# The store of a phase's last slot goes to ScalarE's queue and ahead of the next phase's rows, and the last slot's attention stage goes between two transposes

## The chip, the cores and the metric

The kernel runs on 1 core of a Trainium2 chip. The metric is the device time of one execution in microseconds (us). Three runs of the kernel before are shown, and their median counts.

## What is computed

The input `x` is 16 sequences of 256 tokens with 128 features. With `xn` the layer norm of `x`, the output is `x + attention(xn) + experts(xn)`.

```
energy = norm(xn); topk_idx = top_k(energy, 27)      # per sequence
q from the 27 tokens; k, v from all 256; 16 heads; softmax; out projection
result = mean of the sequence, with the 27 tokens' rows replaced

for l in range(4):                                    # experts, 4 layers
    route each token to 2 of 4 experts (softmax, top 2, weights to sum 1)
    h = gelu((norm(x) * g + b) @ w1 + b1);  y = h @ w2 + b2
    x = sum over its 2 experts of weight * (x + y)
```

The work of the experts depends on the data: which rows go to which expert is known only when a layer's input is known.

## The kernel before

The 4,096 tokens are 32 tiles of 128. Layer 0 of the experts is computed densely, all four experts for all tokens, in 8 steps up to about 300 us of the span. The other three layers are sparse. They are done in 6 **phases** (phase 0 to phase 5), each for one half of the tokens (16 tiles) and one layer: phases 0, 2, 4 take one half, phases 1, 3, 5 the other. A phase has 19 **slots** (`NS = 19`), and a slot is 256 rows of one expert. `g` counts slots from 0 to 113, and `k = g % 19` is the slot's place in its phase.

What a slot `s` takes, and who does it:

- **SyncE** (SP) reads the slot's entry in a table (`fetch`, L497), loads the two weight parts if the expert is a new one (`load_wb1`, L506, 514 KB; `load_wb2`, L515, 320 KB), loads the 256 rows (`load_xs`, L526, 128 KB, from `xs_d`) and stores the 256 result rows (`store_y`, L534, 128 KB, to `ys_d`). All this is one queue in program order. `load_xs` of the first slot of a phase waits until all rows of that phase are scattered, and everything behind it in the queue waits with it.
- **TensorE** (PE) transposes the rows (`transposes`, L1727; in some slots two tiles of `state` beside them, L1734), multiplies them by `w1` (`slot_hidden`, 12 matmuls, L1746 to L1748) and the result by `w2` (`slot_outputs`, 8 matmuls in the program, which the trace shows as 16, L1762).
- **ScalarE** (ACT) copies the transposed rows to `xT_hi` (`keep_tx`, L651) and applies the gelu (`gelu`, L644). `hid` has two buffers, and so have the banks: `slot_hidden` of a slot waits for the gelu of the slot ahead of it.
- **VectorE** (DVE) makes `xT_lo` (`keep_lo`, L1262) and adds the bias to the outputs (`keep_y`, L1274). `keep_lo` of a slot waits for `keep_tx`, and the transposes of the slot behind it wait for `keep_lo`.

Between phases the rows go round a **loop**. In phase `p`, **GpSimd** (POOL) gathers the outputs of phase `p-1` for its half (`gather_all`, 32 indirect DMAs, L808; it starts once all stores of phase `p-1` have landed). VectorE adds them into `state` (`r_combine`, L1137, two tiles in each of the slots `k` = 1 to 8), routes the tokens for the half's next layer, and makes the indexes (`r_index`, for the first group of tiles in slot 8, for the others in slots 11 and 13). GpSimd then scatters the normalised rows to `xs_d` (`scatter_group`, 32 indirect DMAs, L816) for phase `p+1`. So `p+1` can't start before the scatters of phase `p` have landed. After phase 5 a last `gather_all` with its combines ends the kernel.

The **attention** is spread over the slots by hand: each sequence takes a cycle of 6 slots, and `attend(g)` does the stages that fall on `g % 6` on each engine. Stages that matter below: on TensorE `row_first` (L1780, L1783) and `row_scores` (L1816) at 0, and at 0 of a later cycle `spread_results` (L1850); on VectorE `maxima` (L1320, two reductions) at 1 and `rank_tokens` at 2; on ScalarE `exponentials` (L673) at 1, with a table load ahead of it and one behind it for the gelu (L595). The last slot of a phase is `g` = 18, 37, 56, 75, 94 and 113, with `g % 6` = 0, 1, 2, 3, 4 and 5.

The order at the end of a phase, in words. SyncE, in the iteration `k = 17`: store of slot 16, weights, then the rows of slots 0 and 1 of the next phase. In `k = 18`: store of slot 17, weights, rows of slot 2. In `k = 0`: the store of slot 18. TensorE, in `k = 17`: outputs of slot 17, attention, transposes of the next slot 0; in `k = 18`: outputs of slot 18, attention, transposes of slot 1, hidden of slot 0. VectorE takes `keep_y` of slot 18 in the iteration `k = 0`. The iterations of all engines are counted alike, and `B1` to `B5` below are the five places where phase 0 gives way to phase 1, and so on to phase 5.

## Time and profile before

| | |
|---|---|
| median of 3 runs | 1006.21 us (1001.86 to 1006.94) |
| profiled execution | 1004.69 us |
| its span | 1003.0 us |
| PE busy | 824.2 us (82%) |
| DVE busy | 680.0 us (68%) |
| ACT busy | 441.1 us (44%) |
| POOL busy | 436.5 us (44%) |
| mean granted clock of PE | 0.923 |

The span is what the engines' records cover; the execution's own time is 1.7 us longer, and the profiled execution lies between the fastest run and the median. Busy shares are averages over the dense steps, the six phases and the last gathers, and say little about any one of these. The profile names a line of the kernel by L and its number, a tile by its name without its buffer number.

### The profile page before, as it was taken

The numbers are of one execution on the slowest core, as the hardware profiler recorded it, in microseconds if no ns is written. First come the engines' busy times: TensorE is split into PE (matmuls) and PEld (weight loads), VectorE is DVE, ScalarE is ACT, GpSimd is POOL, SyncE is SP. The second block draws the span as 40 slices with busy tenths as digits, with TensorE's granted clock in tenths as the row PEclk, the third lists the DMA queues.
The fourth block names the chain that finished last, engine by engine and source line by source line (L and its number), as shares of the span: only waits on it lengthen the run. The fifth ranks groups of instructions, "written<-read, shape, count | busy, mean of one in ns | idle before, by whom it ended". The sixth has DMA issues, their size and how long they took to land.

```text
span 1003.0 us, 19990 instructions
## 1 busy us (share of the span) xinstructions
PE 824.2 (82%) x6331; PEld 755.6 (75%) x6331; DVE 680.0 (68%) x2803; ACT 441.1 (44%) x1091; POOL 436.5 (44%) x469
## 2 busy tenths in 40 slices
PE   4999998978894998888986999898878899788900
PEld 1859987867784998788986888787868789777900
DVE  6847888957962588487876788678776797343322
ACT  3424452432321555355554646554653555453500
POOL 4100111250240046266673757376753757274065
PEclk9999998989985999889999999999998999999955
DMA  9995011101013525364443555444734643477222
GB/s 270 412 394 146 1 43 42 57 30 43 34 73 111 166 79 154 103 171 114 143 147 91 156 151 179 127 117 142 214 113 136 191 147 104 135 214 211 70 60 76
DMA packets 117689, 134.56 MB, mean 134 GB/s; under 512 B 14560, under 2 KB 89424, under 8 KB 117584
## 3 DMA queue, kind: packets, MB, share of 16 engines
q1 hardware_dynamic: 104056, 107.01, 34.5%
q0 software_dynamic: 12288, 25.19, 8.5%
q10 hardware_dynamic: 1240, 1.08, 0.4%
q8 instruction: 51, 0.84, 0.4%
q14 instruction: 54, 0.44, 0.2%
HBM read 136.49 MB, written 58.74 MB: 195 GB/s over the span
## 4 chain that ended last, share of the span: by engine, by line
PE 44%; DVE 16%; DMA 12%; POOL 10%; ACT 8%; issue 7%; SPq 3%; DVEq 0%; POOLq 0%; ACTq 0%
PE bank L1762 9%; PE bank L1636 8%; DMA xs<-xs_d 5%; POOL w L808 5%; POOL xs_d L816 5%; PE bank L1746 3%; DMA w<-ys_d,idx 3%; ACT hid L644 3%; PE bank L1748 3%; PE bank L1747 3%; PE bank L1727 2%; PE bank L1625 2%; PE bank L1626 2%; PE bank L1627 2%; PE bank L1642 2%
## 5 line engine op out<-in xcount | busy, mean ns | idle before, releaser
L808 POOL DMA_INDIRECT w<-ys_d,idx x192 | 184.2, 959 | 183.6 <-DMA ys_d<-ysb 127.8
L1762 PE MATMUL bank<-wb,hid 128*128 128x128 f32 x1824 | 237.8, 287 | 0.0
L816 POOL DMA_INDIRECT xs_d<-xh,idx x192 | 189.4, 987 | 111.2 <-issue 52.2
L1762 PEld LDWEIGHTS bank<-wb,hid 128*128 128x128 f32 x1824 | 228.5, 204 | 0.2 <-issue 0.2
L644 ACT ACTIVATE hid<-bank,wb 128x256 f32<-128x256 f32 x456 | 180.1, 486 | 10.8 <-PE bank L1748 10.7
L1746 PE MATMUL bank<-xT_hi,wb 128*128 128x256 f32 x456 | 141.5, 310 | 27.9 <-ACT hid L644 18.0
L651 ACT CAST xT_hi<-bank 128x256 fp32r<-128x256 f32 x114 | 42.1, 370 | 260.6 <-PE bank L1727 174.8
L626 ACT ACTIVATE hid<-bank,bias 128x512 f32<-128x512 f32 x128 | 85.7, 688 | 119.6 <-PE bank L1627 119.0
L1262 DVE TENSOR_TENSOR xT_lo<-bank,xT_hi 128x256 fp32r<-128x256 f32 x114 | 47.9, 421 | 125.3 <-ACT xT_hi L651 99.1
L1748 PE MATMUL bank<-xT_lo,wb 128*128 128x256 f32 x456 | 131.2, 288 | 0.0
L1747 PE MATMUL bank<-xT_hi,wb 128*128 128x256 f32 x456 | 130.9, 287 | 0.0
L1636 PE MATMUL bank<-w,hid 128*128 128x128 f32 x1024 | 126.5, 286 | 0.0
L1636 PEld LDWEIGHTS bank<-w,hid 128*128 128x128 f32 x1024 | 124.3, 202 | 1.2
L1746 PEld LDWEIGHTS bank<-xT_hi,wb 128*128 128x128 f32 x456 | 89.0, 195 | 40.4 <-issue 36.3
L1137 DVE SCALAR_TENSOR_TENSOR state<-w,cw,state 128x128 f32<-128x128 f32 x192 | 61.0, 348 | 66.9 <-DMA w<-ys_d,idx 65.2
L1727 PE MATMUL bank<-ident,xs 128*128 128x128 f32 x228 | 47.0, 291 | 57.5 <-DMA xs<-xs_d 57.4
L1747 PEld LDWEIGHTS bank<-xT_hi,wb 128*128 128x128 f32 x456 | 89.3, 196 | 0.0
L1748 PEld LDWEIGHTS bank<-xT_lo,wb 128*128 128x128 f32 x456 | 89.3, 196 | 0.0
L1727 PEld LDWEIGHTS bank<-ident,xs 128*128 128x128 f32 x228 | 27.8, 147 | 62.8 <-issue 62.6
L1274 DVE TENSOR_TENSOR ysb<-bank,wb 128x256 f32<-128x256 f32 x114 | 47.5, 416 | 23.9 <-PE bank L1762 20.1
L1625 PE MATMUL bank<-xT_hi,w_hi 128*128 128x512 f32 x128 | 55.1, 431 | 3.8 <-ACT hid L626 3.8
L1626 PE MATMUL bank<-xT_lo,w_hi 128*128 128x512 f32 x128 | 52.0, 406 | 0.0
(274 smaller groups left out, 1357.3 us busy)
## 6 DMA issues: line engine op xcount, KB each, us to landing
wb<-pk_d SPq DMA_DIRECT2D x114, 514.0 KB
wb<-pk_d SPq DMA_DIRECT2D x114, 320.0 KB
xs<-xs_d SPq DMA_DIRECT2D x114, 128.0 KB
ys_d<-ysb SPq DMA_DIRECT2D x114, 128.0 KB
xs_d<-xs SPq DMA_DIRECT2D x2, 4608.0 KB, 27.5
ys_d<-xs SPq DMA_DIRECT2D x2, 4608.0 KB, 35.1
pk_d<-wb SPq DMA_DIRECT2D x12, 512.0 KB, 3.2
raw<-in_L_ffn_w SPq DMA_DIRECT2D x4, 1024.0 KB, 8.0
```

The source lines that it names most:

```text
L626: A.activation(hid[e % 2][:, f, :], h_ps[e][f][:], ACT.Gelu, bias=bias1[:, e, f:f + 1]).then_inc(act_h[f], 1)
L644: ins = A.activation(hid[s % 2][:, f, 0:W], hid_ps[i][:, (f % 2) * W:(f % 2 + 1) * W], ACT.Gelu, bias=wb1[s % 2][:, 2 * F + f:2 * F + f + ...
L808: G.indirect_dma_start(out=gy[:, t % RING, k], out_offset=None, in_=ys_d[r % 2][:, :], in_offset=bass.IndirectOffsetOnAxis(ap=idx[r % 2][: ...
L816: G.indirect_dma_start(out=xs_d[r % 2][:, :], out_offset=bass.IndirectOffsetOnAxis(ap=idx[r % 2][:, k, t:t + 1], axis=0), in_=xh[:, t], in ...
L1625: T.matmul(h_ps[e][f][:], hi, xT_hi[n % 2][:], start=True, stop=False)
L1626: T.matmul(h_ps[e][f][:], hi, xT_lo[n % 2][:], start=False, stop=False)
L1636: ins = T.matmul(y_ps[e % 2][:, t * D:(t + 1) * D], hid[e % 2][:, f, t * P:(t + 1) * P], w2[:, e, f], start=(f == 0), stop=(f == FC - 1))
L1727: ins = T.transpose(tx_ps[:, c * W + t * P:c * W + (t + 1) * P], xs[:, s % 3, t], ident[:])
L1746: T.matmul(o, hi, xT_hi[s % 2][:, 0:W], start=True, stop=False)
L1747: T.matmul(o, lo, xT_hi[s % 2][:, 0:W], start=False, stop=False)
L1748: ins = T.matmul(o, hi, xT_lo[s % 2][:, 0:W], start=False, stop=True)
L1762: ins = T.matmul(y[:, t * D:(t + 1) * D], hid[s % 2][:, f, t * P:(t + 1) * P], wb2[s % 2][:, f * D:(f + 1) * D], start=(f == 0), stop=(f = ...
```

## The change

The store of a phase's last slot is issued by ScalarE in the iteration `k = 18`, not by SyncE in the next one. Its row in the table is read to a register of ScalarE in the iteration `k = 15`. VectorE takes `keep_y` of slot 18 in the iteration 18 as well, behind that of slot 17. SyncE issues the rows of the next slots 0, 1 and 2 together in `k = 18`, behind the store of slot 17 and the `w2` part of slot 0. On TensorE the outputs of slot 18 stand ahead of the transposes of the next slot 0, and the attention stage of slot 18 stands between the transposes of slots 0 and 1. ScalarE follows: store, `keep_tx` of slot 0, attention stage, `keep_tx` of slot 1, gelu of slot 0.

```diff
@@ SyncE
                 if g > 0:
-                    store_y(g - 1)
+                    if k > 0:
+                        store_y(g - 1)
+                    else:
+                        entries.pop(g - 1)
                     if g + 1 <= LAST:
                         load_wb2(g + 1)
                 if g + 3 <= LAST:
+                    if k == NS - 1:
+
+                        load_xs(g + 1)
+                        load_xs(g + 2)
                     if k < NS - 3 or k == NS - 1:
                         load_xs(g + 3)
                     load_wb1(g + 3)
-                    if k == NS - 2:
-
-                        load_xs(g + 2)
-                        load_xs(g + 3)
...
-            store_y(LAST)
@@ ScalarE
+            def fetch_row(s):
+
+                p, k = divmod(s, NS)
+                act.wait_ge(dve_tab, p + 1)
+                return nc.values_load_multi_w_load_instructions(
+                    tab[p % 2][0:1, k, 0:1], engines=(mybir.EngineType.Activation,), min_val=0, max_val=ROWS - W,
+                    skip_runtime_bounds_check_because="the counts of a half's tokens bound its table")[1][0]
+
+            def store_y(s, row):
+
+                p = s // NS
+                act.wait_ge(dve_ys, s + 1)
+                act.dma_start(ys_d[p % 2][bass.ds(row, W), :].rearrange("(t p) h -> p t h", p=P),
+                              ysb[:, s % 3]).then_inc(st_y[s % 3], 16)
...
-                if g + 2 <= LAST and k != NS - 2:
+                if g + 2 <= LAST and k < NS - 2:
                     keep_tx(g + 2)
-                if g < LAST:
+                if k < NS - 1:
                     gelu(g + 1)
+                if k == NS - 4:
+                    last_row = fetch_row(g + 3)
+                if k == NS - 1:
+                    store_y(g, last_row)
+                if k == NS - 1 and g < LAST:
+                    keep_tx(g + 1)
                 attend(g)
-                if g + 2 <= LAST and k == NS - 2:
+                if k == NS - 1 and g < LAST:
                     keep_tx(g + 2)
+                    gelu(g + 1)
@@ VectorE
-                if g > 0:
+                if k > 0:
                     keep_y(g - 1)
-                if g < LAST and k == NS - 1:
+                if k == NS - 1:
+                    keep_y(g)
+                if k == NS - 1 and g < LAST:
                     keep_lo(g + 1, 0)
                 attend(g)
...
-            keep_y(LAST)
@@ TensorE
                 slot_outputs(g)
-                if k < NS - 2:
-                    attend(g)
-
-                if k >= NS - 2:
-                    attend(g)
-                    if g + 2 <= LAST:
-                        transposes(g + 2)
                 if k == NS - 1 and g < LAST:
+                    transposes(g + 1)
+                attend(g)
+                if k == NS - 1 and g < LAST:
+                    transposes(g + 2)
                     slot_hidden(g + 1)
```

**SyncE at B1.** The rows stand in the order of its queue; `xs` is the load of rows, `ys_d` the store, `wb` a weight part, and the first row here follows the weights of iteration `k = 17`. Before:

```order
L526 ISA
L526 DMA xs<-xs_d 128x2x128
L526 ISA
L526 DMA xs<-xs_d 128x2x128
L497 TENSOR_LOAD tab x2
L534 DMA ys_d<-ysb 128x2x128
L515 ISA
L515 DMA wb_1<-pk_d 128x640
```

Now:

```order
L497 TENSOR_LOAD tab x2
L534 DMA ys_d<-ysb 128x2x128
L515 ISA
L515 DMA wb_1<-pk_d 128x640
L526 ISA
L526 DMA xs<-xs_d 128x2x128
L526 ISA
L526 DMA xs<-xs_d 128x2x128
L526 ISA
L526 DMA xs<-xs_d 128x2x128
```

The store of slot 17 and the `w2` part for the next slot 0 moved ahead of the three loads of rows, the first of which waits for the scatters.

**TensorE at B2** (`g` = 36 and 37), from the outputs of slot 17 on. L1762 is the outputs (L1787 in the changed file), L1727 the transposes (now L1752), L1816 (now L1841) the scores of the attention, L1746 (now L1771) the first matmul of a hidden. Before:

```order
L1762 MATMUL bank<-wb_0,hid 128x128 x8
L1780 MATMUL bank<-ident,norm 128x128 x2
L1783 MATMUL bank<-ident,xn_all 128x128 x2
L1816 MATMUL bank<-raw 108x256 x4
L1727 MATMUL bank<-ident,xs 128x128 x2
L1762 MATMUL bank<-wb_1,hid 128x128 x8
L1727 MATMUL bank<-ident,xs 128x128 x2
L1746 MATMUL bank<-xT_hi,wb_0 128x256
```

Now:

```order
L1787 MATMUL bank<-wb_0,hid 128x128 x8
L1805 MATMUL bank<-ident,norm 128x128 x2
L1808 MATMUL bank<-ident,xn_all 128x128 x2
L1841 MATMUL bank<-raw 108x256 x4
L1787 MATMUL bank<-wb_1,hid 128x128 x8
L1752 MATMUL bank<-ident,xs 128x128 x4
L1771 MATMUL bank<-xT_hi,wb_0 128x256
```

The outputs of slot 18 moved ahead of both transposes; at this boundary TensorE has no attention stage in slot 18, so the transposes follow each other.

**ScalarE at B2**, from the gelu of slot 18 on (`hid` is the gelu's output, `xT_hi` a `keep_tx`, the table loads and the four activations on `raw` are the exponentials). Before:

```order
L644 ACTIVATE hid<-bank,wb_1 128x256 x4
L659 COPY raw<-bank 128x256
L651 CAST xT_hi<-bank 128x256 x2
L644 ACTIVATE hid<-bank,wb_0 128x256 x4
L673 ACT_TABLE_LOAD
L673 ACTIVATE raw<-bank,raw 108x256 x4
L595 ACT_TABLE_LOAD
L595 ACTIVATE warm<-ones 128x1
L651 CAST xT_hi<-bank 128x256
```

Now:

```order
L646 ACTIVATE hid<-bank,wb_1 128x256 x4
L661 COPY raw<-bank 128x256
L724 ISA
L724 DMA ys_d<-ysb 128x2x128
L653 CAST xT_hi<-bank 128x256
L675 ACT_TABLE_LOAD
L675 ACTIVATE raw<-bank,raw 108x256 x4
L597 ACT_TABLE_LOAD
L597 ACTIVATE warm<-ones 128x1
L653 CAST xT_hi<-bank 128x256
L646 ACTIVATE hid<-bank,wb_0 128x256 x4
```

The exponentials moved from behind the gelu of the next slot 0 to between the two `keep_tx`, and the store stands ahead of both.

## Rows read from the trace of the kernel before

**Rows 1.** Page, part 4: the chain that ended last, by line.

```profile
PE bank L1762 9%; PE bank L1636 8%; DMA xs<-xs_d 5%; POOL w L808 5%; POOL xs_d L816 5%; PE bank L1746 3%; DMA w<-ys_d,idx 3%; ACT hid L644 3%; PE bank L1748 3%; PE bank L1747 3%; PE bank L1727 2%; PE bank L1625 2%; PE bank L1626 2%; PE bank L1627 2%; PE bank L1642 2%
```

**Rows 2.** Timeline of SyncE's queue at B2: start, length, engine, line, what.

```profile
527.53 0.94 SPq L526 DMA_DIRECT2D xs<-xs_d  x2
...
530.07 0.34 SPq L515 DMA_DIRECT2D wb<-pk_d  x1
...
537.50 0.40 SPq L534 DMA_DIRECT2D ys_d<-ysb  x1
```

**Rows 3.** Timeline of TensorE at B2, in brackets the idle time before and its releaser.

```profile
522.32 1.95 PE L1762 MATMUL bank<-wb,hid 128*128 128x128 f32 x16
...
529.81 0.41 PE L1727 MATMUL bank<-ident,xs 128*128 128x128 f32 x2 [4.06 <-DMA xs<-xs_d]
530.06 3.44 PE L1762 MATMUL bank<-wb,hid 128*128 128x128 f32 x16
...
535.60 0.36 PE L1746 MATMUL bank<-xT_hi,wb 128*128 128x256 f32 x1 [0.33 <-ACT hid L644]
```

**Rows 4.** Timeline of GpSimd: the first gather of phase 2 and of phase 4.

```profile
540.14 0.99 POOL L808 DMA_INDIRECT w<-ys_d,idx  x1 [15.50 <-DMA ys_d<-ysb]
...
766.73 0.99 POOL L808 DMA_INDIRECT w<-ys_d,idx  x1 [19.55 <-DMA ys_d<-ysb]
```

**Rows 5.** Timeline of GpSimd: the first and the last of phase 2's 32 scatters.

```profile
590.76 1.05 POOL L816 DMA_INDIRECT xs_d<-xh,idx  x1 [6.59 <-DVE idx L1216]
...
633.99 0.97 POOL L816 DMA_INDIRECT xs_d<-xh,idx  x1 [0.30 <-issue]
```

**Rows 6.** Waits of VectorE for gathers, phases 1 to 5, first part of each: us, times, longest.

```profile
DVE state L1137 <- DMA w<-ys_d,idx: 1.0, 2, 0.6
...
DVE state L1137 <- DMA w<-ys_d,idx: 0.2, 1, 0.2
...
DVE state L1137 <- DMA w<-ys_d,idx: 8.0, 6, 2.3
...
DVE state L1137 <- DMA w<-ys_d,idx: 4.7, 4, 2.4
...
DVE state L1137 <- DMA w<-ys_d,idx: 17.3, 9, 3.1
```

**Rows 7.** Waits of TensorE for rows, first part of phases 3, 4 and 5.

```profile
PE bank L1727 <- DMA xs<-xs_d: 7.3, 3, 4.5
...
PE bank L1727 <- DMA xs<-xs_d: 11.8, 4, 7.8
...
PE bank L1727 <- DMA xs<-xs_d: 8.5, 5, 2.3
```

**Rows 8.** Timeline of TensorE: the first transposes at B3, B4 and B5.

```profile
640.19 0.66 PE L1727 MATMUL bank<-ident,xs 128*128 128x128 f32 x2 [4.48 <-DMA xs<-xs_d]
...
753.78 0.66 PE L1727 MATMUL bank<-ident,xs 128*128 128x128 f32 x2 [7.80 <-DMA xs<-xs_d]
...
865.66 0.41 PE L1727 MATMUL bank<-ident,xs 128*128 128x128 f32 x2 [2.29 <-DMA xs<-xs_d]
```

**Rows 9.** Timeline of TensorE at B1, behind the first transposes.

```profile
414.94 1.22 PE L1850 MATMUL bank<-raw 28*128 28x128 f32 x4
416.09 3.78 PE L1762 MATMUL bank<-wb,hid 128*128 128x128 f32 x16
```

**Rows 10.** Timelines of VectorE (maxima) and ScalarE (exponentials, first and last row) at B2.

```profile
531.01 1.28 DVE L1320 TENSOR_REDUCE raw<-bank 108x2 f32<-108x512 f32 x2
...
536.20 1.28 ACT L673 ACT_TABLE_LOAD   x1
...
540.74 0.20 ACT L595 ACTIVATE warm<-ones 128x1 f32<-128x1 f32 x1
```

**Rows 11.** The chain in phase 4: a load of rows that landed late.

```profile
776.86 5.36 DMA xs<-xs_d
```

**Rows 12.** SyncE's loads of table entries to registers: shortest, median, longest ns.

```profile
L497 SPq TENSOR_LOAD <-tab x228: 269/472/1465, 303.1 to 943.2; - x114
```

## The prediction

> **What bounds the kernel now.** I read the chain of waits first. In the phases it mixes the outputs and hidden matmuls with three kinds of work of the loop between phases: the gathers with their landing (5% and 3%), the scatters (5%) and the loads of rows (5%) [rows 1]. A part of the gathers is the tail of the kernel, where nothing else runs; the change doesn't touch it. So I read each phase in two parts, with its start, its eighth slot and its end as marks.
>
> The start, at B2. SyncE issues the first rows at 527.53, as soon as the scatters have landed, and TensorE, idle for 4.06 us, transposes them at 529.81 [rows 2, 3]. Only then does it compute the outputs of slot 18, whose gelu was long done. These 16 matmuls take 3.44 us, against 1.95 us for slot 17's ahead of the idle time [rows 3]: they stand on the path of the new phase, and at a slow rate. Their store is issued at 537.50, 10.0 us behind the rows, since VectorE takes `keep_y` an iteration later and SyncE's queue holds it too; the first gather follows at 540.14, and GpSimd has idled for 15.50 us [rows 2, 4]. In phase 4 it idled for 19.55 us [rows 4].
>
> The second part, from the first index in slot 8 to the next phase. GpSimd issues 32 scatters from 590.76 to 633.99 with little idle time between them [rows 5]. That is 43 us, and TensorE still has to wait for rows at each boundary [rows 3, 8]. So the second part lasts what the scatters last, whatever TensorE does, and its start moves its end. **The change can gain only between a phase's start and its slot 8**, and what it gains there moves everything behind it. Phase 5 has no scatters; there TensorE carries a gain to the end.
>
> What bounds the first part differs by phase. Slots 1 to 8 each combine two gathered tiles, and VectorE waits for gathers for 1.0, 0.2, 8.0, 4.7 and 17.3 us in phases 1 to 5 [rows 6]. In phases 1 and 2 the gathers, late as they are, cost almost nothing: VectorE and TensorE are themselves no earlier. In phases 3 to 5 gathers are the pace.
>
> **Part A, the outputs ahead of the rows.** TensorE can compute slot 18's outputs in its idle time: 4.06 us of idle time takes 1.95 us of work, so about 2 us of idle time is left and the path loses them wholly [rows 3].
> - B1: the outputs (3.78 us) and the attention's results ahead of them (1.22 us) leave the path [rows 9]. The stage at hand is short on the other engines. **5.0 us.**
> - B2: here the exponentials come to stand on ScalarE between the two copies of transposed rows. They can't start before VectorE's maxima, 1.28 us of reductions, which in turn follow the split of slot 0's rows, and they take 4.7 us from the first table load at 536.20 to 540.94 [rows 10]. Slot 1's copy and slot 0's gelu queue behind them, then slot 1's hidden, which TensorE started at 535.60 [rows 3]. By my count: rows at 529.8, split at 531.1, maxima to 532.5, exponentials (their table load lies under the maxima) to 535.9, slot 1's copy to 536.3, first half of the gelu to 537.1. Hidden of slot 1 is then 1.5 us late instead of 3.4 us early. What was behind the exponentials before, the third copy, was late then and comes about equal. VectorE does its next attention stage and the remainders after, not during, the exponentials. Bounds are a gain of 3.4 and a loss of 4.7; I take **a loss of 1.0 us**.
> - B3 to B5: TensorE is 3.4 us earlier at most, but slot 1's hidden also needs slot 1's rows split by VectorE, behind the attention stage there (the ranks at B3, the probabilities at B4). Bounds 0 and 3.4 each; I take 1.1 each, nearer to nothing, since VectorE's stage keeps its length: **3.2 us**.
>
> Sum of A: 5.0 - 1.0 + 3.2 = **7.2 us**.
>
> **Part B, the gathers earlier.** At B2: outputs behind the scores, done by 527.7; `keep_y` to 528.1; ScalarE issues at 528.2 to 528.6; landing as now, where the gather follows the store's issue by 2.64 us (537.50 to 540.14) [rows 2, 4]. First gather at about 530.8 instead of 540.14, **9.3 us** earlier. Where the exponentials or a long idle time lie otherwise it is some 7 to 13 us. What that is worth is the wait that goes. On VectorE that is up to 8.0, 4.7 and 17.3 us [rows 6], but TensorE shows what reaches the path: it waits for rows for 7.3, 11.8 and 8.5 us [rows 7], of which 4.48, 7.80 and 2.29 us are the boundary itself [rows 8]. The rest, 2.8 + 4.0 + 6.2 = 13.0 us, are loads of rows that SyncE issued late because a store ahead of them waited for a VectorE that waited for gathers. With gathers 9 us earlier all of it should go; for phases 1 and 2 I add 0.5 of the 1.2 us. **13.5 us.** Next to be late is VectorE with its own work, and behind it the index of slot 8, for which GpSimd will wait longer than the 6.59 us it does now [rows 5]: it will have the gathers done and nothing to scatter. Bounds of B: nothing, if VectorE's own work takes over at once, and 1.2 + 8.0 + 4.7 + 9.3 = 23.2 us, if all its waits go and count.
>
> **Part C, what goes in front of the rows.** In SyncE's queue the `w2` part (320 KB), issued at 530.07 before, now goes out just ahead of the first rows, and a third load of rows with them [rows 2]. Rows landed 2.3 us from issue at B2 (527.53 to 529.81) and as late as 5.36 us where weights and gathers ran beside them [rows 3, 11]. Bounds per boundary 0 and 3.1 us. At B3 to B5 the idle time leaves the weights at least some us of their own in two of three cases, so I take 0.7 us at four boundaries: **a loss of 2.8 us**.
>
> **Costed at nothing.** ScalarE's load of a register in slot 15 takes 0.47 us by SyncE's median and 1.5 us at most [rows 12]; it lies in the part that the scatters bound. At B5, with 2.29 us of idle time the smallest, that cover is thin, and in phase 5 there is none: up to 1.5 us. ScalarE waits for `keep_y` of slot 18 with `keep_tx` of slot 0 queued behind it; the rows land later than that, so it holds up no one as long as VectorE is idle at a boundary. The last store, in front of the last gathers, changes its engine and not its place: 0.
>
> **The sum**: 7.2 + 13.5 - 2.8 = 17.9 us off the profiled execution's 1004.69 us, so 986.8 us. That execution is 1.5 us under the median of the runs and 2.8 us over the fastest; I put the median of the changed kernel at **987.5 us**.
>
> **A rule against it.** The store gets 10.0 us behind the rows now, and its own issue is 0.40 us long [rows 2]; I count on the first figure, because the queue's order and `keep_y` hold the store, not its issue. The Trainium skill, page "DMA: Bandwidth & Descriptors", section "Issuing engines are not separate DMA queues", says that DMAs begun by several engines end up on the same 16 DMA engines, so that a second issuer saves only the time to initiate a DMA. By that rule alone the store would be worth little more than its issue; what that makes of the time is rival 3.
>
> **Rivals.**
> 1. *VectorE takes over at once (0.13).* In phases 1 and 2 it waits only 1.2 us for gathers and still the phase is no shorter [rows 6]; 3 to 5 would then be like these. Against it: TensorE's 13.0 us of waits. B is nothing: 1004.69 - 4.4 = 1000.3, as a median **1001.5 us**.
> 2. *All of VectorE's waits count (0.15).* B is 23.2, C nothing: 30.4 us off, **975.5 us**. For it: with less idle time ahead, TensorE also keeps its fast rate at the boundaries, 1.5 us each (3.44 against 1.95) [rows 3].
> 3. *The store starts earlier but lands no earlier (0.07)*: it shares the DMA engines with weights, scatters and rows. B is the issue alone, 5 x 0.40 = 2.0: 6.4 us off, **999.5 us**. Against it: loads of rows at the same spot land in 2.3 us.
> 4. *Slower: the first rows land late (0.05).* Place: the loads of slots 0 to 2, with `w2` ahead of them and now gathers beside them, which start only at slot 1 today. Each of the first two loads late by 3.1 us [rows 3, 11] costs 6.2 us at five boundaries, 31 us against a gain of 20.7: **1015 us**. It decides from 4.1 us per boundary on. Against it: the DMA engines move 128 KB per load and the gathers run beside such loads through half of each phase already.
>
> **How the numbers follow.** The forecast has 0.60. The bounds of A and C spread it by some 8 us either way, and rivals 1 to 3 lie at 975.5 to 1001.5; the range **976 to 1000** leaves out about half of rivals 1 and 2 and all of rival 4, under 0.2. A measurement of this kernel tells about 0.5% (5 us) from no change, so faster is below 1001.2. Faster: 0.59 + 0.05 + 0.15 + 0.05 = 0.84. Same: 0.01 + 0.08 + 0.02 + 0.01 = 0.12. Slower: 0.04.
>
> **What the profile would show.** A right: no L1762-like group at 3 us behind the first transposes of a phase; at B2 slot 1's hidden waiting for ScalarE by 3 to 4 us. B right: the first gather within 3 to 6 us of the first rows' issue, VectorE's waits for gathers near zero in phases 3 and 4, GpSimd waiting 10 us or more for the first index. The phase from first rows to first scatter shorter by 4 to 8 us in phases 1, 3, 4, unchanged in phase 2, and the 43 us of scatters unchanged. C right: first rows landing in about 3 us. The forecast is wrong if the scatters spread out in the second part, if TensorE instead of GpSimd ends the phases, or if VectorE's waits go and the first scatter doesn't come earlier.

## The result, and the profile after

| | before | after |
|---|---|---|
| median | 1006.47 us of 20 runs (999.39 to 1011.94) | 998.52 us of 20 runs (991.64 to 1006.96) |
| ratio, 95% interval | | 0.9913 (0.989 to 0.9935) |
| profiled execution, its span | 1004.69, 1003.0 us | 994.49, 992.8 us |
| PE, DVE, ACT, POOL busy | 824.2, 680.0, 441.1, 436.5 us | 820.5, 679.9, 441.4, 435.4 us |

The change is faster by 0.9%. The ratio times 1006.5 is 8.8 us, the medians differ by 8.0 us; the forecast was 17.9 us. All differences in us below that don't name a profile are such ratios times 1006.5. One run of the changed kernel (1006.96 us) was in a slower state and is left out of the ratio, not of the median. The profiled executions differ by 10.2 us, and 4.1 of these lie ahead of the first rows of phase 1, a stretch whose end lies anywhere from 407.2 to 413.8 us in the profiles of this case. So the profiles show where time goes, and the ratios what an edit is worth.

Two tables of marks come first, since the whole case is read in them. Each column is from the timelines of one profiled execution of a kernel. T0 is the issue of a phase's first rows.

| B1 to B5, us | before | after |
|---|---|---|
| last scatter's issue to T0 | 2.9, 3.9, 3.9, 3.8, 4.4 | 4.3, 3.7, 5.1, 5.7, 5.4 |
| T0 to TensorE's first transposes | 2.1, 2.3, 2.3, 3.8, 3.3 | 3.2, 2.7, 3.1, 4.0, 3.5 |
| TensorE idle ahead of them | 3.2, 4.1, 4.5, 7.8, 2.3 | 2.7, 2.5, 4.7, 5.2, 2.1 |
| T0 to first gather | 16.6, 12.6, 12.4, 16.8, 13.5 | 5.1, 4.6, 2.0, 3.9, 5.4 |

| phases 1 to 5, us | before | after |
|---|---|---|
| T0 to first scatter | 68.4, 63.2, 63.1, 67.0 (no scatters in 5) | 65.1, 63.2, 59.8, 65.8 |
| first scatter to the next T0 | 46.9, 47.1, 49.0, 45.4 | 46.1, 48.4, 52.8, 46.5 |
| whole phase | 115.3, 110.4, 112.1, 112.4, 95.4 | 111.2, 111.6, 112.6, 112.4, 91.7 |

The gathers come 8 to 13 us sooner behind T0, as meant. The first parts (T0 to the first scatter) of phases 1, 3 and 4 are shorter by 3.3, 3.3 and 1.2 us. But in phases 3 and 4 the second part (first scatter to the next T0) gives it all back, and phases 2 to 4 are no shorter than before. T0 comes later behind the last scatter at four of five boundaries, and the rows then take longer. These are the first two lines, and the change was to leave them alone.

The page after the change, chain of waits by line. The gathers that had 5% in [rows 1] (L808 there, L832 here) are gone from it; the rows still have 5%, and the outputs (L1787) moved up from 9%.

```profile
PE bank L1787 10%; PE bank L1661 8%; DMA xs<-xs_d 5%; PE bank L1771 5%; PE bank L1773 4%; PE bank L1772 4%; ACT hid L646 3%; PE bank L1752 2%; POOL xs_d L840 2%; ACT raw L675 2%; DVE rem L986 2%; PE bank L1650 2%; DMA w<-ys_d,idx 2%; PE bank L1651 2%; PE bank L1652 2%
```

Timelines of the changed kernel at B2: TensorE, ScalarE, GpSimd. They answer to [rows 2 to 5, 10].

```profile
517.46 2.05 PE L1787 MATMUL bank<-wb,hid 128*128 128x128 f32 x16
522.01 0.41 PE L1752 MATMUL bank<-ident,xs 128*128 128x128 f32 x2 [2.50 <-DMA xs<-xs_d]
...
529.52 0.55 PE L1771 MATMUL bank<-xT_hi,wb 128*128 128x256 f32 x1 [3.79 <-ACT hid L646]
```

```profile
520.13 0.40 ACTq L724 DMA_DIRECT2D ys_d<-ysb  x1
...
522.85 1.28 ACT L675 ACT_TABLE_LOAD   x1
...
528.28 0.35 ACT L653 CAST xT_hi<-bank 128x256 fp32r<-128x256 f32 x1
```

```profile
523.91 0.99 POOL L832 DMA_INDIRECT w<-ys_d,idx  x1 [7.32 <-issue]
...
538.94 1.04 POOL L775 TENSOR_TENSOR root<-norm,half 128x4 f32<-128x4 f32 x1 [5.19 <-DVE norm L931]
...
582.57 1.05 POOL L840 DMA_INDIRECT xs_d<-xh,idx  x1 [9.43 <-DVE idx L1240]
```

The outputs of slot 18 (517.46) now lie in TensorE's idle time. ScalarE stores them at 520.13, and GpSimd gathers at 523.91. Then the exponentials stand between the two copies, and slot 1's hidden waits 3.79 us for ScalarE. GpSimd, with its gathers begun early, waits for VectorE instead: at the root of the norm, and 9.43 us for the first index, where it was 6.59 [rows 5].

Timeline of SyncE's queue in the changed kernel at B3 and B4, and of GpSimd's last scatter and TensorE's first transposes there. They answer to [rows 2, 8].

```profile
629.64 0.40 SPq L534 DMA_DIRECT2D ys_d<-ysb  x1
630.34 0.35 SPq L515 DMA_DIRECT2D wb<-pk_d  x1
630.92 1.49 SPq L526 DMA_DIRECT2D xs<-xs_d  x3
...
740.97 0.35 SPq L506 DMA_DIRECT2D wb<-pk_d  x1
742.22 0.40 SPq L534 DMA_DIRECT2D ys_d<-ysb  x1
742.92 0.35 SPq L515 DMA_DIRECT2D wb<-pk_d  x1
743.51 1.82 SPq L526 DMA_DIRECT2D xs<-xs_d  x3
```

```profile
625.79 0.97 POOL L840 DMA_INDIRECT xs_d<-xh,idx  x1 [0.30 <-issue]
...
737.79 0.97 POOL L840 DMA_INDIRECT xs_d<-xh,idx  x1 [0.30 <-issue]
```

```profile
634.00 0.66 PE L1752 MATMUL bank<-ident,xs 128*128 128x128 f32 x2 [4.73 <-DMA xs<-xs_d]
...
740.05 2.25 PE L1787 MATMUL bank<-wb,hid 128*128 128x128 f32 x16 [2.50 <-ACT hid L646]
747.51 0.66 PE L1752 MATMUL bank<-ident,xs 128*128 128x128 f32 x2 [5.21 <-DMA xs<-xs_d]
```

At B3 the scatters' last issue is at 625.79, and the rows go out 5.1 us later, right behind a store and a `w2` part. The chain of waits of the same execution says what held them:

```profile
627.50 0.60 DVE q L971
628.13 0.44 DVE q_hi L973
...
629.53 0.42 DVE ysb L1298
629.96 0.08 SPq L534
...
630.34 0.35 SPq L515
630.92 2.94 DMA xs<-xs_d
```

VectorE is busy with the root of the norms (L971, L973) until `keep_y` of slot 17 (L1298). SyncE's store of slot 17 waits for that, the `w2` part and the rows stand behind it in the queue, and then the rows fly 2.94 us with the weights beside them. At B4 it is another wait. ScalarE's exponentials delay the gelu of slot 18, for which the `w1` part in SyncE's queue has to wait (740.97). Behind that part stand two loads of table entries, the store of slot 17 (its `keep_y` was done at 741.44) and the `w2` part, and it is 2.54 us to the rows at 743.51. At B5 it is 2.55 us (853.31 to 855.86). SyncE's queue at B4 before the change had 0.58 us there:

```profile
749.40 0.35 SPq L506 DMA_DIRECT2D wb<-pk_d  x1
749.98 0.97 SPq L526 DMA_DIRECT2D xs<-xs_d  x2
```

At B1 and B2 the landing of the last scatters released the rows, and nothing in the queue held them. So three suspects stand ahead of the rows in SyncE's queue: the *hold* by slot 17's `keep_y` (at B3), the *issues* behind the last wait (at B3 to B5), and the *load* of 320 KB of weights with a third load of rows, in flight beside the first two. Some of the experiments below separate them.

Waits over phases 1 to 5 (405 to 945 us: us in total, times, longest), before and after:

```profile
PE bank L1727 <- DMA xs<-xs_d: 43.4, 23, 7.8
DVE state L1137 <- DMA w<-ys_d,idx: 31.1, 22, 3.1
```

```profile
PE bank L1752 <- DMA xs<-xs_d: 28.5, 20, 5.2
PE bank L1771 <- ACT hid L646: 18.2, 11, 3.8
POOL root L775 <- DVE norm L931: 19.8, 4, 6.2
```

VectorE's wait for gathers is gone altogether inside the phases. TensorE still waits 28.5 us for rows.

### The profile page after: what moved, and what is told of

The parts are those of the page before. It is cut to its first block, busy times and chain, and to the rows that moved or that the text cites. A ratio compares the mean times of both kernels' runs of the same rounds, so it can differ in the third digit from the quotient of the medians.

```text
span 992.8 us, 20004 instructions
## 1 busy us (share of the span) xinstructions
PE 820.5 (83%) x6331; PEld 750.3 (76%) x6331; DVE 679.9 (68%) x2803; ACT 441.4 (44%) x1091; POOL 435.4 (44%) x469
## 4 chain that ended last, share of the span: by engine, by line
PE 51%; DVE 18%; ACT 10%; DMA 9%; issue 6%; POOL 4%; SPq 3%; ACTq 0%; DVEq 0%; POOLq 0%
PE bank L1787 10%; PE bank L1661 8%; DMA xs<-xs_d 5%; PE bank L1771 5%; PE bank L1773 4%; PE bank L1772 4%; ACT hid L646 3%; PE bank L1752 2%; POOL xs_d L840 2%; ACT raw L675 2%; DVE rem L986 2%; PE bank L1650 2%; DMA w<-ys_d,idx 2%; PE bank L1651 2%; PE bank L1652 2%
## 5 line engine op out<-in xcount | busy, mean ns | idle before, releaser
L832 POOL DMA_INDIRECT w<-ys_d,idx x192 | 184.1, 959 | 142.7 <-DMA ys_d<-ysb 79.6
L1787 PE MATMUL bank<-wb,hid 128*128 128x128 f32 x1824 | 226.7, 278 | 2.5 <-ACT hid L646 2.5
L1787 PEld LDWEIGHTS bank<-wb,hid 128*128 128x128 f32 x1824 | 217.3, 195 | 3.3 <-issue 3.0
L1771 PE MATMUL bank<-xT_hi,wb 128*128 128x256 f32 x456 | 144.8, 317 | 32.3 <-ACT hid L646 22.5
L1772 PE MATMUL bank<-xT_hi,wb 128*128 128x256 f32 x456 | 133.6, 293 | 0.0
L1773 PE MATMUL bank<-xT_lo,wb 128*128 128x256 f32 x456 | 133.5, 293 | 0.0
L1771 PEld LDWEIGHTS bank<-xT_hi,wb 128*128 128x128 f32 x456 | 91.6, 201 | 44.9 <-issue 33.4
L1772 PEld LDWEIGHTS bank<-xT_hi,wb 128*128 128x128 f32 x456 | 92.3, 202 | 0.0
L1773 PEld LDWEIGHTS bank<-xT_lo,wb 128*128 128x128 f32 x456 | 92.1, 202 | 0.0
L1752 PE MATMUL bank<-ident,xs 128*128 128x128 f32 x228 | 47.4, 292 | 44.2 <-DMA xs<-xs_d 42.3
L1298 DVE TENSOR_TENSOR ysb<-bank,wb 128x256 f32<-128x256 f32 x114 | 47.5, 418 | 31.2 <-PE bank L1787 27.5
L1752 PEld LDWEIGHTS bank<-ident,xs 128*128 128x128 f32 x228 | 27.6, 147 | 50.2 <-issue 47.2
```

The lines of the kernel that those rows point to most:

```text
L832: G.indirect_dma_start(out=gy[:, t % RING, k], out_offset=None, in_=ys_d[r % 2][:, :], in_offset=bass.IndirectOffsetOnAxis(ap=idx[r % 2][: ...
L1752: ins = T.transpose(tx_ps[:, c * W + t * P:c * W + (t + 1) * P], xs[:, s % 3, t], ident[:])
L1771: T.matmul(o, hi, xT_hi[s % 2][:, 0:W], start=True, stop=False)
L1772: T.matmul(o, lo, xT_hi[s % 2][:, 0:W], start=False, stop=False)
L1773: ins = T.matmul(o, hi, xT_lo[s % 2][:, 0:W], start=False, stop=True)
L1787: ins = T.matmul(y[:, t * D:(t + 1) * D], hid[s % 2][:, f, t * P:(t + 1) * P], wb2[s % 2][:, f * D:(f + 1) * D], start=(f == 0), stop=(f = ...
```

## The experiments

Theory: the two gains (outputs ahead of the rows, gathers earlier) are there in the size forecast, and what stands in front of the rows takes half of them back. Rivals: the gathers gain little, because VectorE takes over; or the exponentials at B2 cost most of it. Ratios are to the kernel before, with 95% intervals.

**Rows first.** The changed kernel, with SyncE's order of before at a boundary: rows of slots 0 and 1 ahead of store 17, `w2` and the third load.

```diff
-                    if k == NS - 1:
-                        load_xs(g + 1)
-                        load_xs(g + 2)
                     if k < NS - 3 or k == NS - 1:
                         load_xs(g + 3)
                     load_wb1(g + 3)
+                    if k == NS - 2:
+                        load_xs(g + 2)
+                        load_xs(g + 3)
```

> Edit: the changed kernel, but SyncE issues the rows of the next slots 0 and 1 at the end of iteration 17 as before, ahead of the store of slot 17 and the w2 part. In the changed kernel the first rows went out 0.1, 0.1, 1.3, 1.9 and 1.5 us after the last scatter had landed (its issue plus the 3.8 us of landing), and landed 2.6 to 3.9 us later instead of 2.0 to 3.7. Theory Q (SyncE's queue ate a part of the gain): rows issued with the scatters' landing at B3 to B5, and 0.5 us shorter in flight: 5 to 7 us under the changed kernel's 998.5. Theory V (VectorE and TensorE are the pace, and idle time at a boundary is refilled): the same phases, within 2 us of 998.5. The gathers start about 2 us later than in the changed kernel, since the store of slot 17 goes out behind the rows; that costs nothing by both.

Measured: 985.35 us, **0.9809** (0.9775 to 0.9843), 10.5 us less than the change. The interval is apart from that of the change. Timelines of this kernel at B3: SyncE, TensorE; then its waits as above.

```profile
630.74 0.94 SPq L526 DMA_DIRECT2D xs<-xs_d  x2
632.71 0.40 SPq L534 DMA_DIRECT2D ys_d<-ysb  x1
633.41 0.34 SPq L515 DMA_DIRECT2D wb<-pk_d  x1
633.94 0.37 SPq L526 DMA_DIRECT2D xs<-xs_d  x1
```

```profile
632.99 0.41 PE L1751 MATMUL bank<-ident,xs 128*128 128x128 f32 x2 [2.29 <-DMA xs<-xs_d]
```

```profile
PE bank L1751 <- DMA xs<-xs_d: 19.1, 21, 2.9
```

At B3 the rows are at TensorE 2.25 us from their issue (2.31 before the change), and TensorE's idle time ahead of the first transposes is 0.2, 1.9, 2.3, 2.9 and 0.2 us, 7.6 in all, against 17.2 in the changed kernel. T0 to the first scatter is 63.9, 62.5, 57.7 and 63.0 us. The gain is above the 5 to 7 us that were expected. In front of the rows something costs 10.5 us.

**The exponentials behind slot 1's copy**, in the changed kernel, and then together with the first edit:

```diff
-                attend(g)
+                if k < NS - 1 or g == LAST:
+                    attend(g)
                 if k == NS - 1 and g < LAST:
                     keep_tx(g + 2)
                     gelu(g + 1)
+                    attend(g)
```

> Edit: the changed kernel, but on ScalarE the attention stage of slot 18 stands behind slot 1's copy and slot 0's gelu. Theory A (the exponentials between the copies cost what they hold up): slot 1's hidden at B2 starts about 4 us earlier than the 529.52 - 519.33 = 10.2 us behind the first rows, and the idle time of 3.79 us ahead of it goes; phase 2 shorter by 2 to 4 us, the others unchanged: 994.5 to 996.5. Theory V (VectorE's stages are the pace of phase 2): phase 2 unchanged, since the third copy then waits for the exponentials instead: 998.5 within 2 us.

> Both edits, of e1 and of e2, on the changed kernel. If the two costs are separate their gains add up: by theories Q and A 7 to 11 us under the changed kernel, 988 to 991. If one of them is refilled by the other's engine, no more than the larger of the two.

Measured: 993.0 us, 0.9891 (0.9852 to 0.9929), and both edits 983.62 us, 0.9799 (0.9765 to 0.9833). That is 2.2 and 1.0 us better than without it, both within the intervals; the two edits together are below the 988 to 991 us that were expected. The trace shows the place: in the changed kernel slot 1's hidden starts 7.5 us behind the first transposes at B2, with this edit 3.5 us, and phase 2 is 108.7 us long instead of 111.6. So the exponentials cost some 1 to 3 us there, by figures that noise would allow to be nothing; they are not where half the gain went.

**Gathers late.** The changed kernel, with the gathers of phases 1 to 5 held until the gelu of slot 1. That puts them 15.4, 16.0, 12.9, 15.1 and 14.6 us behind T0, about where they were before, except at B2, where it is 3.4 us later:

```diff
                     pool.wait_ge(st_y[i], 16 * stored((r - 1) * NS, i))
+                if r <= NP:
+                    pool.wait_ge(act_gelu, 2 * ((r - 1) * NS + 1) + 2)
```

> Edit: the changed kernel, but in phases 1 to 5 GpSimd holds its first gather until the gelu of the phase's slot 1 is done, about where the kernel before started to gather. It measures the prediction's part B by itself. By the prediction the early gathers are worth 13.5 us: 1012. By theory V (gathers were no more than a lag that later slots made good) they are worth 0 to 4 us: 998.5 to 1002.5, with VectorE's waits for gathers back at 8 to 17 us in phases 3 and 5 and phases 1 to 4 hardly longer.

Measured: 1011.54 us, **1.0068** (1.0038 to 1.0097): 15.6 us slower than the changed kernel. VectorE's waits for gathers are back (waits of this kernel):

```profile
DVE state L1163 <- DMA w<-ys_d,idx: 41.0, 30, 2.9
```

So the rest of the change, without earlier gathers, is no gain at all. Then the same late gathers in the kernel with rows first, once as it is and once with phase 2 held only by slot 1's hidden, so that its first gather is 13.6 us behind T0 and not 15.8 (12.6 before the change):

```diff
+                if r == 3:
+                    pool.wait_ge(pe_hid, 2 * ((r - 1) * NS + 1) + 2)
-                if r <= NP:
+                elif r <= NP:
                     pool.wait_ge(act_gelu, 2 * ((r - 1) * NS + 1) + 2)
```

> Edit: e1 with the hold on GpSimd of e3 (first gather after the gelu of slot 1). That is the prediction's part A alone on the kernel before: rows in their old order, gathers as late as before, only the outputs and the attention stage moved. The prediction priced it at 7.2 us: 997.8. If the early gathers are what makes A worth something (both needed together), it is 1003 or more. Against e1 it prices part B without the queue's cost: 12.4 us by the prediction.

> Edit: e7, but with the hold of the gathers in phase 2 on slot 1's hidden instead of its gelu. In e7 the first gather of phase 2 stood 15.8 us behind the first rows, 3.2 us later than in the kernel before (12.6), because slot 1's gelu there waits for the exponentials, and phase 2 was 5.4 us longer than before. With it at 12.6 us this is part A alone, with the gathers where they were. Theory J (A is worth nothing without B, since the gathers hold the slots anyway): the gain over the kernel before stays under 3 us, 1003 to 1006. By the prediction's separate price of 7.2 us: 999.

Measured: 1005.73 us, 1.0000 (0.9971 to 1.0028), with the gather at B2 late; and with that mended 1001.1 us, **0.9942** (0.9918 to 0.9966), between the 999 us of the prediction's price and the 1003 of outputs that gain nothing by themselves. The second is the cleaner split: everything but the early gathers is worth 5.8 us, the early gathers 13.4 us more. (Its first gathers lie 14.6, 13.6, 11.8, 15.6 and 12.6 us behind T0, within 2 us of the kernel before.) The first says something of the 15.6 us too: 3.4 us of lateness at B2 is in them, and 2.2 us less of it was worth 5.8 us here, give or take 3.7. So of the 15.6 us up to 5.8 are not the change's.

**Which of the things in front of the rows?** To the kernel with rows first I added one of them at a time: the wait for `keep_y` of slot 17 alone, the third load issued with the first two (its table entry fetched an iteration earlier), and slot 0's `w2` part ahead of the rows. Of the last two edits only the added lines are shown; each load is also taken from its old place.

```diff
                     if k == NS - 2:
+                        sp.wait_ge(dve_ys, g + 1)
                         load_xs(g + 2)
                         load_xs(g + 3)
```

```diff
                     if k == NS - 2:
                         load_xs(g + 2)
                         load_xs(g + 3)
+                        load_xs(g + 4)
```

```diff
                     if k == NS - 2:
+                        load_wb2(g + 2)
                         load_xs(g + 2)
                         load_xs(g + 3)
```

> Edit: e1 (rows ahead of the store and the w2 part, 985.4 us), but SyncE waits for slot 17's keep_y before it issues the two loads, as the changed kernel's queue order made it do; the store and the w2 part still go out behind them. It separates the hold from what is in flight beside the rows. Theory H (the hold): in the changed kernel the first rows went out 0, 1.6, 2.0 and 1.0 us later behind the last scatter than in e1 at B2 to B5, 1.4 us at B1; 5.8 us in all, so 991 us, and the rest of the 12 us is flight. Theory F (flight: the w2 part and a third load beside the first rows, which landed 0.65 us later on average, with TensorE going to its slow rate): 986 us, the hold refilled.

> Edit: e1, but the third load of rows (slot 2) is issued with the first two, ahead of the store and the w2 part. Theory F: the third load is beside the first rows as in the changed kernel, rows land later by some 0.5 us at each boundary, TensorE's idle time passes 2.5 us: 988 to 990. Theory H or neither: within 1.5 us of e1's 985.4.

> Edit: e1, but with the next slot 0's w2 part (320 KB) ahead of the first rows in iteration 17; the store of slot 17 stays behind them. The w2 part brings the hold for slot 17's keep_y with it, which e5 priced at about 3 us by itself (990.1). Theory F: the 320 KB in flight beside the first rows cost 2 to 4 us more, 992 to 994, and with the third load's 2.5 us (e6) the changed kernel's time is made up. Theory H: no more than e5, 990.

Measured: the hold 990.1 us, 0.9841 (0.9805 to 0.9877); the third load 989.93 us, 0.9834 (0.9796 to 0.9872); `w2` 992.67 us, 0.9859 (0.9833 to 0.9885). Against 0.9809 that is 3.2, 2.5 and 5.0 us. They can't be added up, since the `w2` part waits for the same `keep_y` and so has the hold in it; the third load and `w2` together are 7.5 of the 10.5. The intervals of the first two overlap that of the kernel with rows first, and so does that of `w2` by a little. And the edit for the hold hardly holds: in its profile T0 lies 3.0, 2.8, 4.0, 3.8 and 4.6 us behind the last scatter, 18.2 in sum, where the kernel with rows first has 18.4, and its phases 1 to 5 take 526.3 us against 526.6. It shows that the wait comes to little by itself, and not what rows cost that go out late. So I tested the split from the other side: the changed kernel with its store of slot 17 and its hold ahead of the rows, and only `w2` and the third load behind them.

```diff
                         entries.pop(g - 1)
+                    if k == NS - 1 and g < LAST:
+                        load_xs(g + 1)
+                        load_xs(g + 2)
                     if g + 1 <= LAST:
                         load_wb2(g + 1)
                 if g + 3 <= LAST:
-                    if k == NS - 1:
-                        load_xs(g + 1)
-                        load_xs(g + 2)
```

> Edit: the changed kernel, but in iteration 18 the first two loads of rows stand between the store of slot 17 and the w2 part, and the third load stays behind the w2 part. So the store (and the wait for slot 17's keep_y that it brings) is ahead of the rows, the 320 KB and the third load are behind them. It closes the account of SyncE's queue: e1 to e5 priced the wait at 3 us, e6 the third load at 2.5 us, e10 the w2 part at 2 us over the wait, and the changed kernel is 10.5 us over e1. If the store's own issue and its 128 KB in flight carry the missing 3 us: 992 to 994. If the missing 3 us come only from the pieces together: 990 as in e5.

Measured: 988.87 us, **0.9809** (0.9778 to 0.984), the same ratio as with the rows first of all, and better than both 990 and 992 to 994, which were expected. SyncE's queue of this kernel at B3:

```profile
631.29 0.40 SPq L534 DMA_DIRECT2D ys_d<-ysb  x1
631.92 0.94 SPq L526 DMA_DIRECT2D xs<-xs_d  x2
633.16 0.35 SPq L515 DMA_DIRECT2D wb<-pk_d  x1
633.69 0.37 SPq L526 DMA_DIRECT2D xs<-xs_d  x1
```

The hold is there: from the last scatter's issue to T0 it is 4.4, 4.0, 4.4, 5.1 and 7.1 us, 25.0 in sum, where the changed kernel has 24.2 with the issue of `w2` in it. The rows are at TensorE 2.6 us from T0 in the mean, against 3.3 in the changed kernel, and TensorE's waits for rows in the phases are 21.4 us instead of 28.5. So by the ratios the suspect that the chain showed first, the hold, is not what costs the 10.5 us; it is the `w2` part ahead of the rows with the third load right behind them. Two intervals of 3.4 and 3.1 us either way leave room for some 4.6 us of another cost. And the profile of this kernel doesn't bear the ratio out in full: its phases 1 to 5 take 535.0 us, half way between the changed kernel's 539.5 and the 526.6 with rows first. It is of an execution of 991.88 us, the second slowest of six.

**A later root**, on top of rows first and exponentials behind: GpSimd computes the variance's root ahead of its last two scatters, not of its last six, since it waits 5.27 us for VectorE there in phase 3 of the changed kernel, and 3.10 before.

```diff
-                    if r > 0 and t == HT - 4 and r - 1 + EXD < NG:
+                    if r > 0 and t == HT - 2 and r - 1 + EXD < NG:
                         exact_root(var, 2 * (r - 1 + EXD) + 1)
```

> Edit: e4 (983.6 us), with GpSimd's root of the variance two tiles of scatters later (ahead of the last 2 scatters, not the last 6). GpSimd waited 4.2 us in all for VectorE at that root in e4, in two phases, with the last six scatters behind it. If the scatters end a phase, as the prediction says of its second part, that goes: 979 to 980. If TensorE and VectorE end it: 983.6 within 1.5 us.

Measured: 985.64 us, 0.9789 (0.9752 to 0.9826), not to be told from 0.9799. The 979 to 980 us that it would take if the scatters alone ended a phase were not reached.

**The lesson used once more.** If 320 KB in front of the rows cost that much, so might the 514 KB `w1` part of the next slot 1, which stands ahead of the rows before the change too. On top of the last kernel:

```diff
-                    load_wb1(g + 3)
                     if k == NS - 2:
                         load_xs(g + 2)
                         load_xs(g + 3)
+                    load_wb1(g + 3)
```

> Edit: e8 (985.6 us, ratio 0.979), with the rows of the next slots 0 and 1 also ahead of slot 1's w1 part (514 KB) in SyncE's queue. In e8 the first rows of phase 4 went out 6.7 us behind the last scatter's issue, 2.9 us later than its landing, since that part waited for a gelu. Rows should land in about 2.1 us at every boundary (3.5 and 2.8 at B4 and B5 in e1), 3 to 5 us off: 981 to 983. Against it: slot 1's w1 part, now issued behind the rows, is needed 5 to 6 us later; where it lands later than that, TensorE waits for it at L1746's line and the time is 986 to 992.

Measured: **979.72 us** (977.88 to 981.41), 0.9727 (0.97 to 0.9754), 6.2 us under the kernel without this edit (their intervals touch), 18.7 under the changed kernel and 27.5 under the one before. It is the fastest of all, and its interval is apart from those of the changed kernel and of the kernel before. Its waits for rows:

```profile
PE bank L1753 <- DMA xs<-xs_d: 14.1, 18, 1.9
```

The rows don't fly faster for it, as had been expected: they are at TensorE 2.9 us from T0 in the mean, with this edit and without. They go out sooner. T0 lies 18.4 us behind the last scatters in sum, where the kernel without this edit has 23.8, since a `w1` part that waits for a gelu no longer holds them.

## Why the forecast was off

**Part A, outputs ahead of the rows: 7.2 forecast, 5.8 measured** (gathers late, rows first). By single profiles of that kernel and the one before, phases 1 to 5 gain 2.8, -3.0, 1.1, 1.4 and 2.4 us. B1 was too high at 5.0, the loss at B2 too low at 1.0, and B3 to B5, at 4.9 in sum, too low at 3.2. That the sum came near is in part luck, since these misses cancel. The mechanism at B2 is as told: in the changed kernel slot 1's hidden waits 3.79 us for ScalarE and starts 7.5 us behind the first transposes (522.01 to 529.52), where the prediction's count had 7.3.

**Part B, gathers earlier: 13.5 forecast, 13.4 measured** with rows first. In the changed kernel it is 15.6 less up to 5.8 for the gather at B2 that came too late. The marks fit: first gather 4 to 5 us behind T0 (2.0 at B3), no wait of VectorE's for gathers left in phases, GpSimd waiting 9.4 to 12.2 us for the first index. But the sum is better than its terms, and that is luck. Between the profiles of the kernels with late and with early gathers, phases 1 to 5 differ by 1.7, 4.2, 4.8, 2.5 and 1.0 us, where I had put 0.5 for the first two together and 2.8, 4.0 and 6.2 for the others. Waits of a fraction of a us on VectorE in phases 1 and 2 didn't mean that the gathers were free there, and the 17.3 us in phase 5 were mostly covered. The figures are of single executions, and phase 2 has a gather 1 us later than before in the kernel with late gathers; I take from them only that phase 5 gained far less than 6.2 us and phases 1 and 2 more than 0.5.

**Part C, what goes in front of the rows: 2.8 forecast, 10.5 measured.** This is the step that failed, a term of the sum that was mis-sized: 0.7 us at each of four boundaries, between bounds of 0 and 3.1, where 2.1 at each of five was measured. The prediction counted the flight of the rows alone, from their issue to their landing, and that it got nearly right: 3.3 us in the mean in the changed kernel and 2.6 with rows first, 3.3 us in sum over five boundaries. What it put at nothing, without a reason, is that the rows are *issued* later, behind a store and a `w2` part that now stand between the last wait of SyncE and them. From the last scatter's issue to T0 it is 24.2 us in sum in the changed kernel and 18.4 with rows first, 5.8 us more. Issue and flight together bring the rows 9.1 us later, by one profile of each kernel. And the prediction argued that B3 to B5 have idle time that takes the weights; but idle time ahead of the rows was the path itself, and what made it longer counted. With late gathers the same two orders differ by 6.8 us (1.0068 and 1.0000) and not by 10.5, which is within the noise of such a difference. A and B together measured 19.2 us (rows first) where the sum had 20.7, and less 10.5 that is the 8.8 us of the change.

How the 10.5 us divide between issue, hold, flight and clock stays open. The kernel with the store ahead has T0 as late as the changed kernel (25.0 us) and still the ratio of rows first; its profile, with phases half way between, says otherwise. And TensorE, left idle longer, runs slower behind it: the granted clock over the 16 us from T0 is 0.79 in the mean of B1 to B5 in the changed kernel, 0.85 with rows first and 0.87 with the store ahead. If TensorE were the path throughout these stretches, that would be 5.0 to 6.6 us, an estimate from the three clocks and an upper bound, and it can't be added to the rest.

**The hold.** The prediction has no term for rows that wait behind store 17's `keep_y`. The chain shows this wait at B3 alone; at B4 and B5 the wait ahead is that of the `w1` part, as before the change. Taken alone the hold costs 3.2 us by one pair and nothing by the other, and stays open within these bounds and the noise.

**Marks that missed.** First parts shorter by 4 to 8 us in phases 1, 3 and 4: only 3.3, 3.3 and 1.2 after the change. With rows first they are 4.5, 5.4 and 4.0. The second part was not simply what the scatters last: in phase 3 it grew from 49.0 to 52.8 us, 1.9 from a later T0 and about 2 from GpSimd's longer wait at the variance's root (5.27 us, 3.10 before). With rows first it is 48.4. In phase 2 the first part is unchanged, at 63.2 us, as the prediction said, and its scatters still take 43.2 us.

**The rivals.** *VectorE takes over at once* is refuted by the gathers held late: 13.4 us. *All waits count* would need TensorE's waits for rows gone, and 28.5 us of them are left; even with rows first the time is 10 us over its 975.5. *The store lands no earlier*: it left 10.0 us behind the rows before [rows 2] and leaves 0.80 us behind them now (519.33 to 520.13), with the gather at 523.91, 4.6 us behind the rows instead of 12.6. The rule of the Trainium skill, page "DMA: Bandwidth & Descriptors", section "Issuing engines are not separate DMA queues", is that DMAs begun by several engines run on the same 16 DMA engines, and that a second issuer saves only the time to initiate one. The measurement goes beyond its second half: the issue takes 0.40 us, and the store left 9.2 us sooner, since it no longer stands behind a wait in SyncE's queue and its `keep_y` is taken an iteration earlier. No run has the one without the other, so what ScalarE's queue gives by itself is not shown. The first half agrees with part C, where rows took 3.3 us instead of 2.6 with 320 KB of weights just ahead. *Slower, first rows late* was the right mechanism at a third of its price: about 2.1 us per boundary where the rival had 6.2, with 4.1 needed to turn the sign.

**Small slips in the sums.** Three times 1.1 us at B3 to B5 are 3.3 and not 3.2, and the medians of the first three rivals are put 1.2 us over their sums, the forecast's only 0.7. Neither changes an answer.

## What to carry to other kernels

A critical load is as fast as what stands ahead of it and beside it in its queue. When an edit reorders a queue, count for every load on the path the issue slots and the bytes put in front of it, and multiply by the boundaries; a transfer that nobody waits for goes behind it. Look for the last wait ahead of the load in its queue: what stands between the two is on the path (2.54 us at B4, where it was 0.58). Where an edit has a gain and a cost at the same place, forecast the version that keeps only the gain too: here it was one move of lines, worth more than the change itself. And a wait that stands first in the chain at one boundary is a suspect, not a verdict: the hold looked worst at B3, was not what held the rows at B4 and B5, and cost nothing that the ratios could show once the weights stood behind the rows.

## What the runs showed of the hardware

- A load of 128 KB of rows reached TensorE in 2.6 us (mean of B1 to B5) where two went out together with nothing else right behind them, and in 3.3 us with 320 KB of weights 0.58 us ahead and a third 128 KB behind. Moving the `w1` part of 514 KB behind the rows was worth 6.2 us over the kernel and left this time as it was (2.9 us).
- TensorE's granted clock at B2 in the changed kernel, by stretches (columns: stretch, its length, PE busy and instructions, PEld, DVE, ACT, POOL, then granted clock, DMA share, GB/s):

```profile
517.50:519.40 1.90, 1.90 (x18) 1.82 (x16) 0.00 (x0) 0.00 (x0) 0.00 (x0) 1.00 1.00 284
522.00:524.20 2.20, 1.26 (x9) 1.04 (x10) 1.33 (x3) 1.66 (x2) 0.29 (x1) 1.00 0.26 75
524.50:525.60 1.10, 1.10 (x6) 0.94 (x5) 0.37 (x1) 0.67 (x3) 0.80 (x2) 0.50 0.00 0
529.50:533.00 3.50, 3.48 (x16) 3.50 (x17) 3.43 (x16) 0.72 (x3) 2.59 (x4) 0.50 0.27 58
```

The clock was still full for the first matmuls behind 2.50 us of idle time and fell to half (1.2 of 2.4 GHz) only at about 524.3, in the middle of a row of hidden matmuls that ran without a gap; it was still half behind the wait for ScalarE, and matmuls are 0.12 us apart again only from 535.5. Matmuls that waited for nothing took 0.21 us from one to the next instead of 0.12. A sum that counts idle time alone misses this.
- ScalarE's issue of a 128 KB store took it 0.40 us (520.13), the same as SyncE's [rows 2].
